# Splitting the first tokens batch by batch, and making one cache mask per body, in a fused LoRA and attention kernel

## The edit

The `hi` and `lo` parts of the first 512 tokens are written one batch at a time, for all four chunks in one instruction, instead of one chunk at a time for all four batches. Each instruction still handles 512 elements per partition. TensorE waits for the part of its own batch. VectorE masks the LoRA down product of the second half after the first batch's `lo` part instead of after the last. The masks are made one per body, that of batch i+2 behind the rotation of the queries in bodies -2 to 5, with the reordering of the key numbers ahead of the first. The residual is kept as before.

```diff
@@ TensorE: kv_projection
+                if s.at < NB // 2:
+                    pe.wait_ge(x1_lo, s.at + 1)
                 if s.at == NB // 2 - 1:
                     pe.wait_ge(x1_lo_rest, CH)
@@ TensorE: ahead of the bodies
             lora_up(0)
             lora_down(1)
-            pe.wait_ge(x1_lo, CH)
@@ ScalarE
             def split_input(t):
+                if t == 0:
+                    act.wait_ge(x1_ready, CH)
+                    for b in range(NB // 2):
+                        rows = slice(b * P, (b + 1) * P)
+                        nc.scalar.activation(xt_hi[:, :, rows], xt[:, :, rows], ACT.Copy).then_inc(x1_hi, 1)
+                    return
                 for c in range(CH):
@@ VectorE: ahead of the bodies
-            for c in range(CH):
-                dve.wait_ge(x1_hi, c + 1)
-                cols = slice(0, TOK // 2)
-                nc.vector.tensor_tensor(xt_lo[:, c, cols], xt[:, c, cols], xt_hi[:, c, cols].bitcast(F32),
+            for b in range(NB // 2):
+                dve.wait_ge(x1_hi, b + 1)
+                rows = slice(b * P, (b + 1) * P)
+                nc.vector.tensor_tensor(xt_lo[:, :, rows], xt[:, :, rows], xt_hi[:, :, rows].bitcast(F32),
                                         ALU.subtract).then_inc(x1_lo, 1)
-            mask_down(1)
+                if b == 0:
+                    mask_down(1)
@@ VectorE: the bodies
                 if i.at == -1:
-                    dve.wait_ge(mask_ready, 3)
+                    dve.wait_ge(mask_ready, 2)
...
-                if i.at == -2:
-                    mask_keys(range(0, NB // 2))
                 if i.real:
                     lo_probs(i, 2)
                 if ahead.real:
                     rotate_q(ahead)
+                if i.at + 2 < NB:
+                    mask_keys(range(i.at + 2, i.at + 3))
...
                     newton(ahead, slice(0, REP), q_guessed, q_newton, q_scale_ready)
-                if i.at == -2:
-                    mask_keys(range(NB // 2, NB))
```

## What the kernel has to compute

```python
# x: (8, 128, 512); 8 adapters of rank 16; 32 query heads, 8 key heads, head size 128
x = x + einsum('bnr,bor->bno', einsum('bni,bri->bnr', x, B[adapter]), A[adapter])
q, k, v = x @ Wq.T, x @ Wk.T, x @ Wv.T            # then RMS norm and rotation of q and k
k_all = concat([k_cache[block_table], k])         # 512 cached keys and 128 new ones per batch
v_all = concat([v_cache[block_table], v])
valid = concat([arange(512) < cache_seqlens, ones(128)])
scores = where(valid, q @ k_all.T / sqrt(128), -1e30)
x = x + (softmax(scores) @ v_all) @ Wo.T
```

## The kernel as it stood

| what | value |
| --- | --- |
| measured time, median of 3 | 1141.56 us |
| time of the profiled execution | 1141.41 us |
| its span in the profile | 1139.6 us |
| TensorE matmuls (PE), busy | 1103.6 us, 97% |
| VectorE (DVE), busy | 912.2 us, 80% |
| ScalarE (ACT), busy | 758.0 us, 67% |
| GpSimd (POOL), busy | 739.8 us, 65% |
| chain that ended last, by engine | PE 93%, DVE 2%, ACT 1%, DMA 1%, issue 1% |

### Its profile

How to read it: one execution, slowest core, us unless ns; L and a number is a source line. 1 busy time by engine, 2 the same in 40 slices (tenths; PEclk the granted TensorE clock), 3 DMA queues, 4 the chain that set the end, 5 groups by cost and what they waited for, 6 DMA issues and landing times.

```text
span 1139.6 us, 20496 instructions
## 1 busy us (share of the span) xinstructions
PE 1103.6 (97%) x6464; PEld 964.2 (85%) x6464; DVE 912.2 (80%) x2664; ACT 758.0 (67%) x2144; POOL 739.8 (65%) x845
## 2 busy tenths in 40 slices
PE   4789999999999999999999999999999999999997
PEld 2578888888888888888888888888888888888885
DVE  8778788877878878887888788787787878878784
ACT  3376676666767667666767667676676766676663
POOL 7675666665767567576676667666676756766651
PEclk9799999999999999999999999999999999999999
DMA  6224223233233323332232422424224322322220
GB/s 230 66 56 128 59 56 112 61 107 75 56 106 95 92 61 79 87 115 55 74 103 49 128 67 46 112 69 117 56 66 112 103 74 66 92 67 66 65 66 28
DMA packets 184588, 94.65 MB, mean 83 GB/s; under 512 B 138016, under 2 KB 171424, under 8 KB 182560
## 3 DMA queue, kind: packets, MB, share of 16 engines
q1 hardware_dynamic: 175264, 59.78, 20.7%
q0 software_dynamic: 9216, 33.56, 9.7%
HBM read 74.44 MB, written 18.87 MB: 82 GB/s over the span
## 4 chain that ended last, share of the span: by engine, by line
PE 93%; DVE 2%; ACT 1%; DMA 1%; issue 1%; POOL 0%; SPq 0%; POOLq 0%; DVEq 0%; ACTq 0%
PE score_ps L405 19%; PE proj_ps L339 13%; PE proj_ps L341 13%; PE proj_ps L340 13%; PE turn_ps L419 12%; PE o_ps L339 7%; PE o_ps L341 6%; PE o_ps L340 6%; PE turn_ps L394 2%; PE score_ps L385 1%; PE turn_ps L462 0%; DMA kv_raw<-kv,rows_now 0%; PE score_ps L451 0%; DVE pt_lo L726 0%; DMA key_rows<-kv_raw 0%
## 5 line engine op out<-in xcount | busy, mean ns | idle before, releaser
L983 POOL TENSOR_SCALAR probs<-probs,row_inv 128x640 f32<-128x640 f32 x256 | 208.1, 816 | 236.6 <-DVE row_inv L748 236.4
L564 ACT ACTIVATE probs<-probs,row_bias,inv_rms 128x640 f32<-128x640 f32 x256 | 235.3, 919 | 86.0 <-DVE row_bias L743 85.5
L559 ACT ACTIVATE pt_hi<-turn_ps 128x512 fp32r<-128x512 f32 x320 | 188.5, 590 | 155.1 <-PE turn_ps L419 155.1
L726 DVE TENSOR_TENSOR pt_lo<-turn_ps,pt_hi 128x512 fp32r<-128x512 f32 x320 | 216.6, 682 | 36.3 <-ACT pt_hi L559 31.9
L736 DVE CUSTOM_DVE_ANT_0 probs<-score_ps,mask 128x640 f32<-128x640 f32 x256 | 209.0, 816 | 9.0 <-PE score_ps L405 1.2
L339 PE MATMUL proj_ps<-wqkv_hi,xt_hi 128*128 128x256 f32 (+1 forms) x512 | 179.7, 351 | 7.1 <-DVE xt_lo L840 7.1
L419 PE MATMUL turn_ps<-const,probs 128*128 128x128 f32 x1280 | 181.5, 272 | 1.4 <-POOL probs L983 1.2
L341 PE MATMUL proj_ps<-wqkv_hi,xt_lo 128*128 128x256 f32 (+1 forms) x512 | 173.9, 340 | 0.0
L340 PE MATMUL proj_ps<-wqkv_lo,xt_hi 128*128 128x256 f32 (+1 forms) x512 | 172.3, 337 | 0.0
L419 PEld LDWEIGHTS turn_ps<-const,probs 128*128 128x128 f32 x1280 | 152.9, 140 | 20.4 <-POOL probs L983 1.4
L339 PE MATMUL o_ps<-pt_hi,v_hi 128*128 128x512 f32 x320 | 132.9, 415 | 6.4 <-DVE pt_lo L726 5.2
(11 more groups left out here) (108 smaller groups left out, 2342.2 us busy)
## 6 DMA issues: line engine op xcount, KB each, us to landing
key_rows<-kv_raw SPq DMA_DIRECT2D x64, 256.0 KB, 2.6
w_raw<-w_qkv SPq DMA_DIRECT2D x7, 1536.0 KB, 6.9
lora_bt<-key_rows SPq DMA_DIRECT2D x128, 64.0 KB, 2.5
down<-key_rows SPq DMA_DIRECT2D x128, 64.0 KB, 2.5
w_raw<-w_o SPq DMA_DIRECT2D x8, 1024.0 KB, 5.3
out<-acc SPq DMA_DIRECT2D x8, 256.0 KB, 2.2
probs<-x_t SPq DMA_DIRECT2D x2, 512.0 KB, 4.9
probs<-x_t SPq DMA_DIRECT2D x1, 1024.0 KB, 10.5
```

The lines of the kernel that those rows point to most:

```text
L559: nc.scalar.activation(pt_hi[:, (s.at + k) % 2, :], turn_ps[:, k % 2, :], ACT.Copy).then_inc(p_hi, 1)
L564: nc.scalar.activation(row, row, ACT.Exp, bias=row_bias[:, s.slot, h:h + 1], scale=inv_rms[:, s.slot, h:h + 1], accum_out=row_sum[:, s.slo ...
L726: nc.vector.tensor_tensor(pt_lo[:, slot, :], turn_ps[:, k % 2, :], pt_hi[:, slot, :].bitcast(F32), ALU.subtract).then_inc(p_lo, 1)
L983: nc.gpsimd.tensor_scalar(row, row, row_inv[:, s.slot, h:h + 1], 1.0, ALU.mult, ALU.mult).then_inc(p_scaled, 1)
```

## A guess before measuring

TensorE was taken to bound the kernel from about 86 us. Savings of 1.9, 1.27 and 2.9 us, together 6.1 us, less 1 us given back, net 5.1 us, gave 1136.5 us, range 1134.3 to 1139.6 us.

## Timing with the edit

New time over old: 0.9960, so close to no change.

The changed kernel took 1136.92 us, the median of 6 runs between 1135.88 and 1138.82 us; the kernel before took 1141.85 us, the median of its 6 runs. The ratio is 0.9960 with a 95% interval from 0.9949 to 0.9970, so the kernel became faster by about 4.9 us. The forecast was 1136.5 us, and the measured time lies in its range. The profiled execution took 1136.35 us with a span of 1134.6 us, 5.0 us less than the span before.

What follows compares the result with a forecast made beforehand.

Steps and rivals of the forecast that it cites:

- the one it named last: Ahead of the first scores, from 50.18 us: four masks leave the chain, some 2.9 us saved.
- its first two terms: Ahead of the first scores: early projection removes 1.9 us of VectorE idle time; three masks leave the chain, 1.27 us.
- 1.9 us of VectorE's idle time: Early projection: VectorE's waits before the first key rotation, 1.39 us, and before the next sum, 0.52 us, go.
- three masks ahead of the first query rotation: Before the first query rotation: three of four masks leave the chain, 1.27 us; reordering and first mask give nothing.
- the four masks from 50 us: Just ahead of the first scores: masks of 3.00 us with their overlap leave the chain, some 2.9 us saved.
- the forecast's slower rival: First scores: GpSimd and key gathers hold them but for 1.9 us, all seven masks exposed, 1144.9 us; slower had chance 0.04.
- the masks in the bodies: Bodies -1 to 5: seven masks of 0.42 to 0.75 us each, 1 us in all exposed, given back.

## Looking back

### Why the prediction was right in its time and wrong in three of its terms

The forecast was 1136.5 us, and 1136.92 us was measured. The main cause of the gain is the one it named last: the masks of batches 4 to 7 left VectorE's list directly ahead of the first scores. Moving the masks alone took the time to 0.9964 of before [0.9950, 0.9977], where the whole change has 0.9960 [0.9949, 0.9970]; putting only those four back into the changed kernel gave 0.9982 [0.9973, 0.9992]; and the split by batches alone gave 0.9993 [0.9984, 1.0002], no difference that can be measured. With the masks of batches 0 to 3 alone put back the ratio stayed at 0.9960 [0.9946, 0.9974]. So the last four masks, with the clock behind their wait, are worth 0.22% of the 0.40%, the split 0.07% and the first four nothing; the 0.11% that is left lies within these intervals and is not shown to belong to any part.

The sum, however, came out by errors that cancel. In the two profiled executions the span fell by 5.0 us, and the parts are read at four marks: 0.23 us stood ahead of VectorE's first subtraction, whose start differs by up to 1.13 us between the profiled executions; 0.43 us had been gained by the first kept residual, 2.91 us more by the first scores, 1.57 us more by the second query rotation, and 0.14 us was lost from there to the end. That the sum met the time is luck: 2.8 us too much in its first two terms stood against 1.57 us of clock that it left out, 0.86 us of cost that did not come and the 0.23 us.

- *That 1.9 us of VectorE's idle time would go with the early projection, and 1.3 us with three masks ahead of the first query rotation.* Wrong: 3.2 us were forecast, and 0.43 us had arrived at the first kept residual, which stands behind both in VectorE's list. The idle time ahead of the first key rotation did go, and this rotation came 1.44 us earlier, counted from the first subtraction. But the sums behind it then waited 1.26 and 1.02 us for the up products (the second matmuls of the LoRA layer), and 0.59 us was left at the last sum. The first projection ran earlier, TensorE then waited 2.68 us, and its granted clock was 0.55 while the last up products ran (3.47 us for four). With unused matmuls in the early idle stretches they took 1.98 us, and the first kept residual came 0.92 us earlier. Then VectorE was slow beside GpSimd: the three small Newton steps ahead of the query rotation (128x1, for the norm's inverse root) each ended, after the change, with one of GpSimd's four subtractions for the second half of the tokens, which follow each other by 1.25 us. These subtractions end 17.4 us after VectorE's first one before the change and after it, so 0.19 us was left behind the steps; no run moved the subtractions, and that they hold the steps is read from the traces alone. And the reordering of the key numbers behind the rotation took 1.87 us instead of 0.9: GpSimd's sum of the queries is released by the same rotation and ran from 39.32 to 40.73 us. With the first four masks and the reordering put back ahead of the rotation the reordering took 0.91 us and the time was 0.9960 of before, as with the change. So three masks fewer and a longer reordering gave 0.24 us together.
- *That the four masks from 50 us give 2.9 us.* Right in the profiled execution: 2.91 us between the marks. The queries' rounded part was ready when the last Newton step ended, and the first scores began when VectorE had written the queries' remainder, at 50.46 us; neither GpSimd nor the key gathers held them, as the forecast's slower rival had it. In the traces of three other kernels without these masks in that place (the masks alone moved, the first four put back, the early idle time filled) the same stretch shrank by only 1.4 to 1.6 us, because the second key projection ran at the low clock up to the scores; up to the second query rotation they gained 3.3 to 3.4 us where the change gained 4.48 us.
- *That the masks in the bodies cost 1 us.* Too much: after the second query rotation the profiled execution loses 0.14 us in all. The seven masks took 0.48 us each but for one of 0.96 us, and in the chain of waits from 50 to 165 us only the last of them appears, with 0.40 us.
- *What the sum left out: the clock.* Behind the 3.06 us for which TensorE waited on the masks, the first scores and the second query projection ran partly at half the clock, 6.38 us up to the rotation against 4.81 us after the change. Twelve unused matmuls in that wait, with the masks left where they were, made it 4.82 us, and the kernel 0.9988 of before [0.9979, 0.9997], 1.4 us.

What stays open is how much of the clock's 1.57 us belongs to the change in every execution. With the split alone, where the same masks stood ahead of the scores, a wait of 1.60 us was followed by the upper level, and a low stretch came at 86 us instead; with the masks alone the low level lasted to 52.7 us and the second key projection held up the scores. The changed kernel's runs spread over 2.9 us, and only one of them has a trace, the third fastest of six. With the last four masks put back the ratios give 2.5 us, where its trace shows 4.47 us for these masks and the clock behind them up to the second query rotation.

These are the two views of the reordering's four copies in the trace by tile, before (durations in ns, shortest, median, longest, then the first and last start):

```profile
L822 DVE COPY key_order<-const x4: 264/273/369, 38.3 to 38.9; 128x128 f32<-128x128 f32 x4
```

and after, with one copy of 1332 ns:

```profile
L829 DVE COPY key_order<-const x4: 252/258/1332, 39.2 to 40.8; 128x128 f32<-128x128 f32 x4
```

GpSimd's timeline after has the operation beside it:

```profile
39.32 1.41 POOL L984 TENSOR_TENSOR q_cos<-q_cos,q_sin 128x512 f32<-128x512 f32 x1 [0.81 <-DVE q_sin L689]
```

One copy of four, not all four, is long, and by about the length of GpSimd's operation. The Trainium skill, page "SBUF — State Buffer", section "Who interferes with whom", says that whichever of a VectorE copy in a two-port mode and a GpSimd operation comes first holds the shared ports for its whole instruction and the other blocks; this trace agrees, with 1332 ns beside 1.41 us. DMA does not explain it: the mean busy share of its engines was 0.85 during these 1.87 us, and 0.92 during the 0.91 us that the reordering took with the first four masks put back.

And these are, from the timelines of GpSimd and VectorE, GpSimd's four subtractions and the last Newton step that ended with them, before:

```profile
33.16 5.02 POOL L1044 TENSOR_TENSOR xt_lo<-probs,xt_hi 128x512 fp32r<-128x512 f32 x4
...
37.00 1.20 DVE L701 TENSOR_TENSOR residue<-guess,half_var 128x1 f32<-128x1 f32 x1
```

and after:

```profile
32.95 5.01 POOL L1050 TENSOR_TENSOR xt_lo<-probs,xt_hi 128x512 fp32r<-128x512 f32 x4
...
36.78 1.20 DVE L710 SCALAR_TENSOR_TENSOR inv_rms<-residue,guess 128x1 f32<-128x1 f32 x1
```

### What to carry to other kernels

Look for work that stands directly ahead of the first use of the bounding engine and is needed only later: moving 2.9 us of masks off that place paid 2.91 us in the profiled execution, while an earlier start of TensorE and three masks fewer ahead of a rotation paid 0.43 us together, because VectorE then waited at other places, for TensorE's up products and with GpSimd's subtractions. When work is moved, read what the other engines do at its new place: an operation of another engine that is released by the same event can double its time, as the reordering went from 0.93 to 1.87 us. And where TensorE waits, price the matmuls behind the wait at the clock that the trace shows there, since a wait of 3.06 us was followed by another 1.57 us of slow matmuls.

### What the runs showed of the hardware that was not expected

TensorE's low level can outlast a stretch in which it is busy: before the change the residual's transposes kept it busy for 4.97 of 5.10 us (42.9 to 48.0 us) at a granted clock of 0.50. How long the level lasted differed between profiled executions with nearly the same work there: to 48 us before the change, to 51 us with the early idle time filled, to 52.7 us with the masks alone. And matmuls whose results nobody reads made a kernel faster by 1.4 us.

Operations on a single column were long beside GpSimd as well: the three steps of the Newton iteration ahead of the first query rotation (128x1) took up to 1.26 us each while GpSimd subtracted, and 0.15 us in the next body, where it did not.
